# Filler matmuls and an earlier gate in the second and third feed-forward of a four-layer gated block

## The edit

Fourteen fillers come in and two go out. In the second feed-forward, three fillers are put between the third and fourth gate and two behind the bias matmuls; two fillers behind the first down projections go, and the seventh and eighth gate products move ahead of the third and fourth transposes, with ScalarE's last two silus moved forward to match. The fifth batch gets three fillers by the general function (`if b == HB`), put ahead of its wait for codes. In the third feed-forward, the third batch's gate goes ahead of the transposes of the second half's codes; `s_gu` is counted twice per batch there, so that silu waits for the gate alone and `inner2` for the up product; and three fillers stand on each side of the first down projection.

```diff
@@ ScalarE, second feed-forward
             scale1(1)
+            silu1(6)
             codes1(2)
-            silu1(6)
+            silu1(7)
             codes1(3)
-            silu1(7)
             scale1(2)
@@ ScalarE, third feed-forward
             def silu2(batches):
                 for b in batches:
-                    eng.wait_ge(s_gu, 14 + b + 1)
+                    eng.wait_ge(s_gu, 14 + 2 * b + 1)
...
-            silu2(range(0, 2))
+            silu2(range(0, 3))
             z_transposed(5, 1)
-            silu2(range(2, 4))
+            silu2(range(3, 4))
@@ ScalarE, fourth feed-forward (the count only)
-                eng.wait_ge(s_gu, 22 + n + 1)
+                eng.wait_ge(s_gu, 30 + n + 1)
@@ VectorE
             def inner2(b):
                 eng.wait_ge(s_silu, 14 + b + 1)
+                eng.wait_ge(s_gu, 14 + 2 * b + 2)
@@ TensorE, gate_up1
+                    if b >= 2:
+                        eng.wait_ge(s_h_ready, 6 + b - 1)
+                    if b == HB:
+                        keep_busy(3, SBK[0])
                     if b % HB == 0:
                         eng.wait_ge(s_zct, 1 + b // HB + 1)
-                    if b >= 2:
-                        eng.wait_ge(s_h_ready, 6 + b - 1)
@@ TensorE, second feed-forward
             gate_up1(range(2, 3))
+            keep_busy(3, TB[0])
             gate_up1(range(3, 4))
...
+            keep_busy(2, TB[0])
             transpose_h1(0)
             transpose_z_codes(1)
             gate_up1(range(4, 5))
...
             down1(0)
             down1(1)
-            keep_busy(2, OB[1])
+            gate_up1(range(6, 7))
             transpose_h1(2)
-            gate_up1(range(6, 7))
+            gate_up1(range(7, 8))
             transpose_h1(3)
-            gate_up1(range(7, 8))
@@ TensorE, third feed-forward
             for b in range(B):
-                if b == 2:
+                if b == 3:
                     transpose_z(5, 1, 2, ZQ, s_f4_done)
...
-                mm(SBK[2 * (b % 2)][:, 2 * P:I0], ..., WF2T[:, 2, 0:96], start=True, stop=True)
+                mm(SBK[2 * (b % 2)][:, 2 * P:I0], ..., WF2T[:, 2, 0:96], start=True, stop=True).then_inc(s_gu, 1)
...
             for b in range(1, HB):
                 transposed2(b)
+                if b == 1:
+                    keep_busy(3, OB[1])
                 down2(b - 1)
+                if b == 1:
+                    keep_busy(3, OB[1])
```

More of the change, by code:

```diff
@@ L2472, in _ @@
                    start=True, stop=True)
-                mm(SBK[2 * (b % 2)][:, 2 * P:I0], ZT[:, b, :], WF2T[:, 2, 0:96], start=True, stop=True)
+                mm(SBK[2 * (b % 2)][:, 2 * P:I0], ZT[:, b, :], WF2T[:, 2, 0:96], start=True, stop=True).then_inc(s_gu, 1)
                 mm(SBK[2 * (b % 2) + 1][:, 0:2 * P], ZT[:, b, :], WF2T[:, 3:5, :].rearrange("p c d -> p (c d)"),
```

## The computation

```python
x = x + tanh(g_ffn[1]) * L1_ffn(layernorm(x))
x = x + tanh(g_xattn[2]) * L2_xattn(layernorm(x), ctx)
x = x + tanh(g_ffn[2]) * L2_ffn(layernorm(x))

def L1_ffn(x):                      # inner width 512
    gate = silu(bitlinear(x, w_gate)); up = bitlinear(x, w_up)
    return bitlinear(gate * up, w_down)     # each bitlinear rounds its input per token

def L2_ffn(x):                      # inner width 352
    gate = fp4_linear(x, w_gate); y = fp4_linear(x, w_up)
    return fp4_linear(silu(gate) * y, w_down)   # input rounded to FP4 in blocks of 16
```

## Baseline

| | before |
|---|---|
| median of three runs (lowest to highest) | 231.81 us (231.43 to 232.06) |
| the profiled execution: its time, span | 230.7 us, 228.8 us |
| TensorE busy | 200.1 us (87%) |
| VectorE busy | 182.3 us (80%) |
| ScalarE busy | 144.6 us (63%) |
| GpSimd busy | 76.8 us (34%) |
| second feed-forward, about | 81 to 102 us of the span |
| third feed-forward, about | 127 to 161 us of the span |

### Profiler output for the unedited kernel

How to read it: one execution, slowest core, us unless ns; L and a number is a source line. 1 busy time by engine, 2 the same in 40 slices (tenths; PEclk the granted TensorE clock), 3 DMA queues, 4 the chain that set the end, 5 groups by cost and what they waited for, 6 DMA issues and landing times.

```text
span 228.8 us, 4052 instructions
## 1 busy us (share of the span) xinstructions
PE 200.1 (87%) x1411; PEld 147.1 (64%) x1411; DVE 182.3 (80%) x504; ACT 144.6 (63%) x282; POOL 76.8 (34%) x107
## 2 busy tenths in 40 slices
PE   6989798799999877977999788699999999999895
PEld 3664465466778634555797566687588877874384
DVE  4389899978994697899488879989978888478882
ACT  6567898777876775787735643454765566634640
POOL 5152240087499678304405412224020002121300
PEclk9999999999999995899999999979999999999999
DMA  5565402312222000000000000000000000000003
GB/s 163 130 190 127 134 1 24 30 13 17 15 14 13 7 0 0 0 3 1 1 3 0 0 3 0 0 0 0 3 0 0 4 0 0 3 0 3 0 0 92
DMA packets 25874, 5.69 MB, mean 25 GB/s; under 512 B 17806, under 2 KB 25599, under 8 KB 25855
## 3 DMA queue, kind: packets, MB, share of 16 engines
q1 hardware_dynamic: 25855, 5.45, 12.2%
HBM read 4.23 MB, written 0.52 MB: 21 GB/s over the span
## 4 chain that ended last, share of the span: by engine, by line
PE 53%; DVE 25%; ACT 14%; issue 5%; POOL 2%; POOLq 0%; DVEq 0%; ACTq 0%
PE OB L2234 10%; PE TB L2208 5%; PE SB L2195 4%; PE SB L1938 3%; PE OB L2480 3%; ACT H L1170 2%; PE OB L1938 2%; DVE H L1354 2%; DVE HQ L1731 2%; PE TB L2328 2%; PE OB L2254 1%; DVE HQ L1740 1%; ACT Z L1080 1%; DVE HC L1738 1%; DVE f4a L1204 1%
## 5 line engine op out<-in xcount | busy, mean ns | idle before, releaser
L752 ACT ACTIVATE HQ<-TB 128x512 f32<-128x512 f32 (+1 forms) x36 | 18.8, 526 | 17.2 <-PE TB L2208 16.6
L2234 PEld LDWEIGHTS OB<-VC,HQ 128*128 128x128 f32 x240 | 27.9, 192 | 2.0 <-ACT HQ L752 1.2
L2234 PE MATMUL OB<-VC,HQ 128*128 128x81 f32 (+2 forms) x240 | 28.6, 273 | 0.2
L1424 DVE TENSOR_REDUCE mxu<-SB 128x8 f32<-128x616 f32 x24 | 18.0, 791 | 8.0 <-PE SB L2195 8.0
L1938 PE MATMUL SB<-identb 128*128 128x512 bf16 x86 | 22.8, 379 | 1.1 <-ACT H L1170 1.1
L604 POOL TENSOR_SCALAR veps<-meanvar 128x4 f32<-128x4 f32 x9 | 2.8, 316 | 56.0 <-DVE meanvar L1209 56.0
L2208 PE MATMUL TB<-ident,SP 128*128 128x128 f32 x120 | 17.4, 276 | 1.4
L972 ACT ACTIVATE SP<-SP,rstd 128x616 f32<-128x616 f32 x24 | 18.0, 799 | 0.4 <-DVE SP L1430 0.4
L1430 DVE TENSOR_TENSOR SP<-SB,mxu 128x616 f32<-128x616 f32 x24 | 17.9, 788 | 0.0
L2208 PEld LDWEIGHTS TB<-ident,SP 128*128 128x128 f32 x120 | 13.3, 142 | 4.4 <-issue 4.4
L1204 DVE TENSOR_REDUCE hm<-H 128x1 f32<-128x512 f32 (+1 forms) x22 | 14.9, 683 | 0.5
(11 more groups left out here) (426 smaller groups left out, 532.3 us busy)
## 6 DMA issues: line engine op xcount, KB each, us to landing
X<-in_x SPq DMA_DIRECT2D x2, 256.0 KB, 3.3
C<-in_ctx SPq DMA_DIRECT2D x2, 154.0 KB
WF<-in_L_ffn_w_gate SPq DMA_DIRECT2D x2, 128.0 KB, 2.5
WF<-in_L_ffn_w_up SPq DMA_DIRECT2D x2, 128.0 KB, 2.2
WF<-in_L_ffn_w_gate SPq DMA_DIRECT2D x1, 256.0 KB, 2.8
WF<-in_L_ffn_w_up SPq DMA_DIRECT2D x1, 256.0 KB, 3.2
WF<-in_L_ffn_w_down SPq DMA_DIRECT2D x1, 256.0 KB, 3.8
WIN<-in_L_ffn_W_in SPq DMA_DIRECT2D x1, 256.0 KB
```

The source lines that it names most:

```text
L752: act(dst, src, ACT.Copy).then_inc(name, 1)
L1424: step(v.tensor_reduce(most(i), hd.piece_of_scores(SB4, i), AX.X, ALU.max))
L2234: last = mm(copies_of(hd, i, at, k), PTT[:, u % 2, i * hd.ch + c, :], vc[:, u * hd.ub + i, c, 0:k].unsqueeze(1).to_broadcast([P, hd.copies ...
```

## On the chip

The kernel now needs 1.1% less time.

| | before | after |
|---|---|---|
| median (lowest to highest), beside each other on one chip | 231.62 us (229.81 to 232.06) | 228.54 us (228.12 to 229.09) |
| ratio, 95% interval | | 0.9885 (0.9843 to 0.9928) |
| the profiled execution: time, span | 230.7 us, 228.8 us | 228.18 us, 225.9 us |
| mean granted clock in it | 0.978 | 1.0 |

What follows compares the result with a forecast made beforehand. Two chains were taken to bind: late TensorE work delaying ScalarE in the second feed-forward, VectorE's pace in the third. Savings 1.0 + 0.75 + 0.85 = 2.6 us, from 231.81 to 229.2 us, range 228.0 to 231.2 us.

Steps and rivals of the forecast that it cites:

- The clock in the second feed-forward: Second feed-forward, TensorE at clock 0.50 between 90 and 92 us: eight fillers were to bring full clock; 1.0 us saved.
- The order there: Second feed-forward: ScalarE's 1.90 us of waits shrink until VectorE's two codes and products bind; within the 1.0 us saved.
- The third batch's gate ahead of the late transposes: Third feed-forward: the gate no longer stands behind transposes of late codes, so VectorE's 0.87 us wait goes; about 0.75 us saved.
- The down projection at full clock: End of third feed-forward: at full clock it ends before VectorE's last rounding, so the 0.98 us wait goes; about 0.85 us saved.
- The other side: The shifted schedule lets the clock fall in an attention stage TensorE bounds, fillers' delay on top: 232.6 us; slower, chance 0.06.
- Nothing was lost on the way: Second and third feed-forward: both are on the path to the end, so their savings add to 2.6 us.

## Looking back

### Why the prediction was right, and where it was not

The forecast was 229.2 us (228.0 to 231.2), a saving of 2.6 us; the measured median is 228.54 us, and the saving 3.1 us by the medians, 2.7 us by the ratio, and 3.2 us by the three stretches of the two traces. The main cause is that TensorE's clock no longer falls to half in either feed-forward: with the fillers alone and every gate, silu and transpose in its old place, the kernel took 229.00 us beside 231.22 us (ratio 0.9905), the second feed-forward 19.18 us instead of 20.53, and the end of the third's rounding, from VectorE's product of the seventh batch to the first update of X, 5.12 us instead of 6.18. The clock is worth 2.1 of the 3.2 us; the remaining 1.1 us come from the new order in the third feed-forward.

- **The clock in the second feed-forward (forecast: eight fillers hold it, 1.0 us saved).** Right in cause and near in size, 1.07 us, but as the sum of two parts. At full clock the old order takes 19.18 us, which is 1.35 us less than before (20.53). The new order without fillers left the clock at 0.50 and took 20.59 us, so the fillers are what holds it: of 37 runs of the five kernels with these fillers none shows the mean clock of a fall there, 31 of the 43 runs of the kernel before do (0.978, 0.984 or 0.985). That the sum came so near to the forecast is in part luck, as the next point shows. The Trainium skill, "TensorE: Matmul & The Clock Gate", section "What's actually happening", has the clock gated by how busy the array has been, between two levels. The trace agrees on the levels, with 1.00 and 0.50 (2.4 and 1.2 GHz) on either side of the fall, and the kernel with the fillers alone, at a mean clock of 1.0 in nine of ten runs, fits the rest of it in this stage.
- **The order there (forecast: ScalarE's waits of 1.90 us shrink until VectorE's work binds; no cost was put on the new order).** VectorE did bind, but that the order costs nothing failed. With the old order put back into the full change the stretch was 19.18 us, with the new one 19.43 to 19.47 us in three traces: it costs 0.3 us. The last gate starts only when VectorE's product of the sixth batch has freed its banks, 12.69 us after the first silu in either order; ScalarE reaches the last silu 13.39 us after the first one in both. In the old order it does two codes while it waits, and 0.35 us of waiting remain; in the new one the second code stands behind that silu, ScalarE waits 1.00 us, and the scaling that follows comes 0.48 us later (14.45 instead of 13.97 us after the first silu). By the end of the stretch 0.2 us of it are made up, and another 0.1 us before the third feed-forward, which begins 24.95 us behind the stretch with the old order at full clock and 24.85 us behind it with the new one.
- **The third batch's gate ahead of the late transposes (forecast: the wait of 0.87 us goes, 0.75 us saved).** Right in mechanism, too small in size: 1.10 us, and the same in every kernel that has the new order (18.49 to 18.51 us) and in none that lacks it (19.60 and 19.61). What was left out of the term is the earlier silu: released by the gate's product alone, the second silu lets VectorE do its first two products back to back (0.95 us for both, from 130.90), and the second ends 5.68 us after the last product of the first half's rounding started, where it was 6.00 us. So 0.32 us came on top of the 0.87 us, and VectorE's new wait of 0.22 us for the fourth batch's up product took some of it back; the remaining 0.13 us lie in VectorE's instructions between, which follow one another more closely. No run took the earlier gate and the earlier release of silu apart.
- **The down projection at full clock (forecast: six fillers keep the clock, its wait of 0.98 us goes, 0.85 us saved).** The size was a little low, 1.05 us, since the wait went whole and the update itself followed VectorE's rounding with no wait between. The cause given for it failed in part. The clock need not be held by these fillers: without them the full change kept it in seven of nine runs (228.78 us). And with the change made in the second feed-forward alone, the third being the code of before, it kept it in seven of ten (229.62 us), though TensorE's busy time over the 21.4 us up to the place of the fall was 16.20 us in its trace as in that of the kernel before. So what shortened this stretch is the full clock (5.12 us in that trace too, with the old code), but that the six fillers bring it is not shown. In the kernel before 39 of 43 runs show the mean clock of a fall in the third (0.978 or 0.993), in the six other kernels and the full change at most 10 of 57. TensorE's pauses in the third alone do not decide it, and what else does stays open. The Trainium skill, "TensorE: Matmul & The Clock Gate", section "What's actually happening", says that the gate's watch runs free of the kernel's start, so that one kernel meets it differently from run to run. The 27, 12 and 4 runs of the kernel before at 0.978, at 0.993 and at 0.984 or 0.985 fit that, but no run tests it, and why nearly every variation shifted the odds the same way no run here shows.
- **The other side (the clock falls in an attention instead).** It did not happen: the page after shows the clock in its top tenth in all forty slices, and from the update of X to the end it is 76.1 us in both traces.
- **Nothing was lost on the way (forecast: both feed-forwards are on the path to the end).** The way from the second feed-forward to the third's rounding took 24.85 us before and after, so that each stretch's saving arrives at the end whole.

Of the 0.6 us between the forecast saving of 2.6 us and the 3.2 us of the stretches, 0.35 us lie in the front of the third feed-forward, 0.2 us in the down projection and 0.07 us in the second feed-forward, where the order's cost of 0.3 us is hidden in a term that the fillers alone would have made 1.35 us.

### What to carry to other kernels

Cut two traces at the same instructions and compare the stretches: here they repeat to 0.05 us at one clock, while whole times of one kernel spread over 1 us and more. Before a silu or gate is moved forward, look at what frees its bank: if that does not come earlier, the move only pushes other work behind a wait. And when a clock fall disappears with fillers, take the fillers out of the finished kernel once, since the fall may go without them.

### What was not expected of the hardware

The same instructions with the same pauses of TensorE (busy 16.20 of the 21.4 us before) led to half clock in one kernel and to full clock in another, and by the mean clocks within one kernel from run to run. For the kernel before this made groups of runs: of its first 25 runs those at a mean clock of 0.978 had a median of 231.59 us (17 runs) and those at 0.993 one of 229.88 us (7 runs), 1.7 us apart; of its other 18 runs, 231.06 us (10 runs) and 229.81 us (5 runs), 1.2 us apart. That is about what the fall in the second feed-forward costs by its stretch, 1.35 us.
